# Two graph attention layers on one core: another order of the opening, and layer 1's weights in two parts

## What was changed

At the opening, the constants are loaded by ScalarE's queue, the tables are loaded earlier, row block 0's branch bits are made in two halves, signs and thresholds come later, the masks of row block 2 are unpacked quarter by quarter as the shares of row block 0 end, and row block 1's shares are spread otherwise. The next layer's features of row blocks 0 and 1 are both made within row block 3, and ScalarE's copies for them stand ahead of its flags.

In layer 1, the scale of the features comes from a bound (a row norm of the normalised input times the largest column norm of the matrix) in place of their measured maximum. Column blocks 0 to 55 get a shift of their own and their weights are made by VectorE and ScalarE during the last three row blocks of layer 0, in the memory of `s2_row`; the last 8 column blocks get the final shift. The two parts are summed in PSUM banks of their own, and for each row block two copies and one addition bring them to one scale. The first three row blocks of layer 1 start with the first part.

```diff
...
-        slots1 = [wts_neg[:, :, :].rearrange("p t c -> p (t c)").bitcast(F32)[:, g * GJ * D:(g + 1) * GJ * D]
-                  for g in range(NG)]
+
+        FIRST = NG - 1
+        TA = GJ * FIRST
+        wts_first = s2_row[:, :].bitcast(F16)[:, 0:TA * COLS].rearrange("p (t c) -> p t c", c=COLS)
+        flat_edges = edges[:, :, :].rearrange("p q c -> p (q c)").bitcast(F32)
+        flat_present = present[:, :, :].rearrange("p q c -> p (q c)").bitcast(F32)
+        slots1 = (flat_edges[:, 0:GJ * D], flat_edges[:, GJ * D:2 * GJ * D], flat_present[:, GJ * D:2 * GJ * D],
+                  codes[:, :, :].rearrange("p b c -> p (b c)").bitcast(F32))
+        y1_on_dve = (0, 1)
...
+        acc1_ps = [(bank[0], bank[1]), (bank[2], bank[3]), (bank[4], bank[5])]
...
             load_x(0)
-            sp.dma_start(h_rhs[:, 0:D], w0t).then_inc(const_in, 16)
-            sp.dma_start(ba_sb[:, :], ba.to_broadcast([P, 1])).then_inc(const_in, 16)
             load_x(1)
-            sp.dma_start(b0_row[:, :], b0.to_broadcast([P, D])).then_inc(const_in, 16)
             for c in range(2, CHUNKS):
                 load_x(c)
...
-                (b0_sb[:, :], b0_col, const_in),
+                (b0_sb[:, :], b0_col, const_in), (h_rhs[:, 0:D], w0t, w0t_in),
+                (b0_row[:, :], b0.to_broadcast([P, D]), bias_in), (ba_sb[:, :], ba.to_broadcast([P, 1]), bias_in),
             ):
                 act.dma_start(dst, src).then_inc(landed, 16)
+            act.wait_ge(dve_const, 1)
+            nc.scalar.activation(veps[:, :], sig_bias[:, 0:1], ACT.Sigmoid)
...
+            nc.scalar.activation(veps[:, :], sig_bias[:, 0:1], ACT.Exp)
             for c in range(CHUNKS - 4, CHUNKS):
                 copy_s2(c)
-                if c == CHUNKS - 4:
-                    act.wait_ge(s2_copied, 3 * CHUNKS // QUARTERS)
-                    make_signs(2, 0)
-            nc.scalar.activation(veps[:, :], sig_bias[:, 0:1], ACT.Exp)
...
             act.wait_ge(bias_ready, 1)
             nc.scalar.activation(v[:, 0, :], s12[:, :, 1], ACT.Exp, bias=cst[:, 3:4])
             nc.scalar.activation(v[:, 1, :], s12[:, :, 1], ACT.Exp, bias=cst[:, 4:5], scale=SLOPE).then_inc(exp_out, 1)
             act.wait_ge(s2_copied, CHUNKS)
+            make_signs(2, 0)
             make_signs(3, 0)
 
...
                 copy_acc(n - 1, u)
-                if n >= 3:
+                if n == 3:
+                    copy_x1T(0)
+                if n >= 4:
                     copy_x1T(n - 2, u)
                 if not last:
                     make_present(0, n + 3, u)
+                    if n == 3:
+                        copy_x1T(1)
                     make_present(1, n + 3, u)
...
-                if n == 2:
-                    copy_x1T(0)
...
+            def high_first(g):
+                if g == 0:
+                    act.wait_ge(branch_made, TILES)
+                if g in y1_on_dve:
+                    act.wait_ge(y1_dve, g + 1)
+                else:
+                    act.wait_ge(h1_in[g], 16)
+                    if g >= len(slots1):
+                        act.wait_ge(lo1, g - len(slots1) + 1)
+                    slot = slots1[g % len(slots1)].rearrange("p (j d) -> p j d", d=D)
+                    for j in range(GJ):
+                        last = nc.scalar.mul(slot[:, j, :], h1_all[:, GJ * g + j, :],
+                                             vK[:, 0, GJ * g + j:GJ * g + j + 1])
+                    last.then_inc(y1_act, 1)
+                    act.wait_ge(y1_act, g - len(y1_on_dve) + 1)
+                high_half(wts_first, slots1[g % len(slots1)], g, 1.0 / LO).then_inc(hi1, 1)
+
+            iteration(TILES - 3, last=True)
+            act.wait_ge(shifted, 1)
+            nc.scalar.activation(v[:, 0, 0:TA], s_dst[:, 0:TA], ACT.Exp, bias=top[:, 1:2]).then_inc(exp_out, 1)
+            for g in y1_on_dve:
+                high_first(g)
+            act.wait_ge(scaled, 2)
+            act.wait_ge(words_turned[1], 16 * JH)
+            high_first(2)
+            iteration(TILES - 2, last=True)
+            high_first(3)
+            high_first(4)
+            iteration(TILES - 1, last=True)
+            high_first(5)
             copy_x1T(TILES - 2)
+            high_first(6)
             copy_acc(TILES - 1)
             copy_x1T(TILES - 1)
...
+            act.wait_ge(shifted, 2)
+            nc.scalar.activation(v[:, 0, TA:TILES], s_dst[:, TA:TILES], ACT.Exp, bias=top[:, 3:4]).then_inc(exp_out, 1)
+            nc.scalar.activation(scale_first[:, :], top[:, 0:1], ACT.Exp, bias=top[:, 3:4]).then_inc(scale_made, 1)
+            act.wait_ge(y1_dve, len(y1_on_dve) + 1)
+            high_half(wts_neg, slots1[0], FIRST, 1.0 / LO).then_inc(hi1, 1)
...
+                first, rest = acc1_ps[2 if n == 2 else b]
+                nc.scalar.mul(acc[:, b, 0:COLS], first[:, 0:COLS], scale_first[:, 0:1])
+                nc.scalar.copy(acc[:, b, COLS:2 * COLS], rest[:, 0:COLS]).then_inc(acc1_copied, 1)
...
-                if c == 12:
+                if c in (10, 12):
                     dve.wait_ge(h_added, 1)
                     dve.wait_ge(s2_copied, CHUNKS // 2)
-                    make_branch(0)
-                if c == 14:
-                    make_edges_low(0)
+                    half = c // 2 - 5
+                    nc.vector.tensor_scalar(edges[:, half, :], s2_row[:, half * CH:(half + 1) * CH], thr[:, 0:1],
+                                            NEG_BYTE, ALU.is_gt, ALU.add).then_inc((branch_half, branch_made)[half], 1)
+            dve.wait_ge(branch_half, 1)
...
             def make_masks(n, u=0):
                 t, b = 2 * u + n, n % 2
                 dve.wait_ge(words_turned[b], 16 * (u + n // 2 + 1))
-                if n >= 2:
+                if n == 2:
+                    for q in range(QUARTERS - 1, -1, -1):
+                        dve.wait_ge(shares_done, 2 * (QUARTERS - q))
+                        for kind in range(2):
+                            last = unpack_quarter(words[:, b], masks[:, b, kind], 1 - kind, q)
+                    last.then_inc(masks_made, 1)
+                    return
+                if n > 2:
                     dve.wait_ge(acc_done, t - 1)
                 unpack(words[:, b], masks[:, b, 1], 0)
                 unpack(words[:, b], masks[:, b, 0], 1).then_inc(masks_made, 1)
...
-                src = acc[:, b, 0:COLS]
-                if two_branches:
-                    chained(nc.vector.tensor_tensor(total[:, :], acc[:, b, 0:COLS], acc[:, b, COLS:2 * COLS], ALU.add))
-                    src = total[:, :]
+                chained(nc.vector.tensor_tensor(total[:, :], acc[:, b, 0:COLS], acc[:, b, COLS:2 * COLS], ALU.add))
+                src = total[:, :]
...
+                step(nc.vector.scalar_tensor_tensor(k1[:, 7:8], k1[:, 5:6], k1[:, 4:5], k1[:, 6:7], ALU.mult, ALU.add))
+                step(nc.vector.tensor_scalar(k1[:, 0:1].bitcast(I32), k1[:, 7:8].bitcast(I32), 0x7F800000,
+                                             None, ALU.bitwise_and))
+                step(nc.vector.reciprocal(k1[:, 1:2], k1[:, 0:1]))
+                nc.vector.tensor_scalar(k1[:, 3:4], k1[:, 1:2], 1.0 / N, None, ALU.mult)
+                step(nc.vector.tensor_scalar(k1[:, 2:3], k1[:, 1:2], TOP, None, ALU.mult))
+
+            def largest(nth, last):
+                dve.wait_ge(h1_made, last)
+                nc.vector.tensor_reduce(top[:, 2:3], s_dst[:, 0:last], AX.X, ALU.max).then_inc(max1_in, 1)
...
                 t = 2 * u + n
                 if masked:
                     make_masks(n + 1, u)
+                if n == 2:
+                    bound_features()
+                if n == 3:
+                    finish_h1(0)
                 if coded:
                     make_edges_high(n + 2, u)
                     make_codes(n + 2, u)
-                fold_tile(fold, t - 1, 1 - n % 2, True, acc_copied, x_res_landed[(n - 1) % 2],
+                fold_tile(fold, t - 1, 1 - n % 2, cst[:, 5:6], acc_copied, x_res_landed[(n - 1) % 2],
                           16 * (u + (n - 1) // 2 + 1), stats_made)
+                for job in after:
+                    job()
                 if branched:
                     make_branch(n + 3, u)
-                if n >= 2:
-                    if n >= 3:
-                        finish_h1(n - 2, u)
+                if n >= 3:
+                    finish_h1(n - 2, u)
+                for job in beside:
+                    job()
                 normalise(t - 1, 1 - n % 2, rstd_made, x1_made, xh_stored[(n - 1) % 2],
                           16 * (u + (n - 1) // 2) if n >= 3 else None)
+                if n == 2:
+                    scale_features()
                 if branched:
                     make_edges_low(n + 3, u)
-                if n == 2:
-                    finish_h1(0)
...
+            iteration(TILES - 3, branched=False, after=(lambda: largest(1, TA),))
+            shift(1)
+            dve.wait_ge(signs_made, 2 * TILES)
```

(217 more changed lines are left out.)

171 lines of the change are left out of this document (71 added, 100 removed).

## The computation

```python
x, adj = _rec_inputs()
def _L0_gnn_ref(node_features, adjacency_matrix, W, b_W, a_vec, b_a):
    ...
    h = node_features @ W.T + b_W
    a1, a2 = (a_vec[:D_OUT], a_vec[D_OUT:])
    e = (h @ a1)[:, None] + (h @ a2)[None, :] + b_a[0]
    e = jnp.where(e > 0, e, 0.2 * e)
    scores = jnp.where(adjacency_matrix > 0, e, jnp.float32(NEG_INF))
    attention = jax.nn.softmax(scores, axis=1)
    h_prime = attention @ h
    return h_prime

def _L1_gnn_ref(X, A, W_fc, b_fc, w_att, b_att):
    ...
    H = X @ W_fc + b_fc
    d = H.shape[1]
    s_src = H @ w_att[:d]
    s_dst = H @ w_att[d:]
    scores = s_src[:, None] + s_dst[None, :] + b_att
    scores = jnp.where(A > 0, scores, jnp.float32(NEG_INF))
    alpha = jax.nn.softmax(scores, axis=1)
    return alpha @ H
x = _layernorm(x + _L0_gnn_ref(x, adj, ...), axis=-1)
x = _layernorm(x + _L1_gnn_ref(x, adj, ...), axis=-1)
return x
```

## The kernel as it stood

| | |
|---|---|
| time, median of 3 runs | 1530.94 us (1528.82 to 1531.32) |
| time of the profiled execution | 1529.17 us |
| its span | 1527.0 us |
| mean granted TensorE clock | 0.975 |
| TensorE busy | 1445.0 us, 95% |
| VectorE busy | 1213.1 us, 79% |
| ScalarE busy | 891.2 us, 58% |
| GpSimd busy | 270.9 us, 18% |
| one product of 128 x 128 by 128 x 258 | 273 ns (they overlap) |

### Profiler output for the unedited kernel

One profiled execution on the slowest core, in us unless ns is written; L12 is line 12 of the kernel. 1 busy time (PEld: TensorE's weight loads), 2 busy tenths in 40 slices (PEclk: granted clock), 3 DMA queues, 4 the chain that ended last, 5 costly groups with the idle time before them and its releaser, 6 DMA issues. The chain is left out here.

```text
span 1527.0 us, 36337 instructions
## 1 busy us (share of the span) xinstructions
PE 1445.0 (95%) x12870; PEld 1269.4 (83%) x12870; DVE 1213.1 (79%) x2779; ACT 891.2 (58%) x750; POOL 270.9 (18%) x336
## 2 busy tenths in 40 slices
PE   7676999999999999999999999993999999999998
PEld 7555888888888888888888888882888888888887
DVE  5987898888988888888998889935776666666665
ACT  6997888888888888888888888702100000000000
POOL 0001222212212212222122122104101001001001
PEclk9878999999999999999999999995999999999999
DMA  7479999999999999999999999632121211211210
GB/s 263 173 245 295 329 348 342 333 349 329 344 347 342 338 340 342 345 327 323 361 341 348 321 336 359 218 90 79 51 60 53 59 53 53 59 52 53 59 52 24
DMA packets 173877, 348.91 MB, mean 228 GB/s; under 512 B 78752, under 2 KB 124704, under 8 KB 141088
## 3 DMA queue, kind: packets, MB, share of 16 engines
q1 hardware_dynamic: 173280, 348.51, 69.6%
q10 hardware_dynamic: 576, 0.13, 0.0%
HBM read 302.45 MB, written 29.36 MB: 217 GB/s over the span
## 5 line engine op out<-in xcount | busy, mean ns | idle before, releaser
L1066 PE MATMUL psum<-wts_neg,masks 128*128 128x258 f16 x3968 | 882.2, 273 | 1.3 <-DVE masks L755 1.3
L1066 PE MATMUL psum<-wts_pos,masks 128*128 128x258 f16 x3968 | 882.2, 273 | 0.0
L465 ACT ACTIVATE present<-adj_in,sig_bias 128x2048 fp8e3<-128x2048 int32 x256 | 503.9, 1992 | 0.0
L1159 PE MATMUL psum<-wts_pos,masks 128*128 128x258 f16 x3968 | 443.7, 273 | 0.0
L1159 PEld LDWEIGHTS psum<-wts_pos,masks 128*128 128x128 fp8e4 x3968 | 386.5, 97 | 57.0
L1066 PEld LDWEIGHTS psum<-wts_neg,masks 128*128 128x128 fp8e4 x3968 | 386.0, 97 | 52.5 <-issue 1.5
L1066 PEld LDWEIGHTS psum<-wts_pos,masks 128*128 128x128 fp8e4 x3968 | 387.1, 98 | 50.0
L755 DVE TENSOR_SCALAR masks<-words 128x1024 uint16<-128x1024 uint16 x768 | 270.8, 422 | 108.5 <-PE psum L1159 44.2
L966 POOL TENSOR_TENSOR veps<-mv,eps 128x1 f32<-128x1 f32 x128 | 149.6, 1169 | 1145.6 <-DVE mv L801 1145.6
L473 ACT ACTIVATE edges<-s_row,neg_thr 128x2048 int8<-128x2048 f32 x128 | 255.3, 1994 | 66.4 <-DVE codes L670 66.4
L600 ACT COPY acc<-psum 128x258 f32<-128x258 f32 x64 | 24.0, 375 | 423.0 <-PE psum L1159 420.3
(11 more groups left out here) (119 smaller groups left out, 821.4 us busy)
## 6 DMA issues: line engine op xcount, KB each, us to landing
adj_in<-in_adj SPq DMA_DIRECT2D x256, 1024.0 KB, 6.7
words_dram<-words SPq DMA_DIRECT2D x64, 256.0 KB, 5.7
present<-words_dram SPq DMA_DIRECT2D x64, 256.0 KB, 2.6
xh_dram<-scratch SPq DMA_DIRECT2D x64, 128.0 KB, 5.8
masks<-in_x SPq DMA_DIRECT2D x16, 256.0 KB, 4.8
x_res<-in_x SPq DMA_DIRECT2D x64, 64.0 KB, 5.3
adj_in<-xh_dram SPq DMA_DIRECT2D x8, 512.0 KB, 7.1
x_res<-xh_dram SPq DMA_DIRECT2D x64, 64.0 KB, 1.8
```

The lines of the kernel that those rows point to most:

```text
L465: nc.scalar.activation(present[:, q, :].bitcast(FLAG), adj_in[:, q, :], ACT.Sigmoid, bias=sig_bias[:, 0:1], scale=64.0, saturate=False).th ...
L1066: last = nc.tensor.matmul(acc_ps[b][kind][:, 0:COLS], stationary(masks[:, b, kind], j), wts[:, j, :], start=(n == 0), stop=(n == TILES - 1))
L1159: last = nc.tensor.matmul(acc_ps[b][0][:, 0:COLS], stationary(mask1(t, b), j), wts_pos[:, j, :], start=(j == 0), stop=(j == TILES - 1))
```

## Expected

TensorE was taken to bound the kernel, with time lost at the opening and the seam: 1530.9 - 29.5 (seam) - 15 (opening) + 1 (layer 1's second copy and addition) = 1487 us, range 1478 to 1500.

## Measured

Faster: a run takes 1.7% less time than it did.

| | before | after |
|---|---|---|
| time, median | 1529.88 us (4 runs) | 1503.53 us (4 runs, 1502.29 to 1504.17) |
| ratio | | 0.9825, 95% interval 0.9810 to 0.9839 |
| span of the profiled execution | 1527.0 us | 1501.4 us |
| row block 3 of layer 0: sums copied | 161.75 us | 156.03 us |
| last row block of layer 0: sums copied | 1027.52 us | 1025.18 us |

The kernel is 26 us faster (1.75%), 17 us less than forecast and outside the range of 1478 to 1500 us. Of the 25.6 us by which the spans differ, 23.3 us lie behind layer 0 (499.5 - 476.2) and only 2.3 us before its end (1027.5 - 1025.2).

A forecast was written before the change was run, and what follows sets the result against it.

The forecast's parts named there:

- the sum (44 us): Whole kernel: 29.5 us gained at the seam and 15 us at the opening, less 1 us lost in layer 1.
- the 12.3 us for which TensorE waits for ScalarE's copy: Opening, row block 2 of layer 0: this wait of 12.3 us goes, since the copy now stands ahead of the flags.
- the lead in masks that goes: Opening: the lead the long pause gave is lost; codes to masks take 9.6 us, close to 14.4; 1 us off.
- in place of 15: Opening of layer 0: gain of 15 us from the copy's wait, loads and tables, less the lost lead.
- forecast 4 for the loads and tables: Opening: constants leave the queue of the x chunks, table load and flags move behind; 4 us of the 8.3 gained.
- The second step: Seam: the last eighth's chain fits behind about 18.5 us of products over three row blocks at once.
- 6 us were kept for waits: Seam: 6 us of the 35.5 us lost there stay, about 2 for ScalarE's delayed copy, about 4 for last rows.
- 2 where ScalarE makes weights in row block 62: Layer 0's last blocks: ScalarE, busy with weights, delays the copy of a transposed block; about 2 us kept.
- 4 at the last rows: Seam: about 4 us of waiting kept for the last normalised rows.
- forecast gain of 29.5 us: Seam between the layers: of 35.5 us lost, all but 6 us is gained, 29.5 us.
- Layer 1's second copy and addition: Layer 1, each row block: hidden except behind the last one, 1 us lost.
- The slower outcome: Layer 0: without the lead, the mask round runs slower than TensorE's block; 1 us in each of 60 gives 1547; slower 0.03.

## Looking back

### Why the prediction was wrong

**The main cause of the gain was as forecast.** The kernel before lost 35.5 us between its layers, because layer 1's weights were made while TensorE waited. With seven eighths of them made during layer 0's last three row blocks, TensorE starts layer 1 at once. The opening's edits alone gave 1522.4 us, and adding the weights in two parts 1503.5 us: 19 us of the 26 are the seam's, 7 the opening's. The direction was right, and the sum (44 us) was 17 us too high, about 8 at the opening and 9 to 10 at the seam.

**The step that failed first: the 12.3 us for which TensorE waits for ScalarE's copy of a transposed block at the opening were to go, since the copy now stands ahead of the flags.** It stands ahead of its own row block's flags, but behind those of the row block before, and ScalarE takes its queue in order. TensorE waited 9.7 us for the same copy one row block later, and then ran at a granted clock of 0.50. The Trainium skill says in "PSUM — Partial Sum Buffer", section "Engine vs sequencer instructions", that the queues of ScalarE and VectorE are strictly first in, first out; the trace agrees, since the flags of the row block before ended at 139.2 us, the two copies of sums followed, and this copy began at 139.84, 9.3 us after TensorE had stopped. Nor is the place of the copy all of it: with the products that need it moved from 8 to 50 of 64, TensorE waited 6.8 us in the next row block for normalised rows, and the time fell by only 1.5 us, 1503.5 to 1502.1, within the spread of the runs (and from 1500.5 to 1495.5 in a kernel that also had layer 1's masks earlier). As the traces read, what holds the opening is the round of masks, codes, transposing transfer and flags: the chain that ended last passes through one such transfer (9.0 us), the masks, codes and flags before this copy, and a round took 14.55 us, of which VectorE was busy for 13.1, as long as TensorE's row block of 14.43. No run made the round shorter, so that is argued and not shown. The forecast took off 1 us for the lead in masks that goes; this was the term that was mis-sized. The gain at row block 3 was 5.7 us in place of 15: 3.8 us are there before row block 0 ends (the last low half of the weights ends at 104.8, before at 108.6; forecast 4 for the loads and tables) and 1.9 us come from all the rest.

**The second step: the chain to the last eighth of layer 1's weights was to fit behind the products of the first three row blocks, and 6 us were kept for waits.** The chain does fit: its weights were ready at 1041.1, 8 us before the third row block ended. What I left out is that three row blocks taken together also end together. Their first fold could not start before 1048.1, and VectorE had the masks of the fourth row block behind this fold. TensorE waited 6.0 us for them and then lost 3.0 us to the low clock. With these masks made ahead of the fold, the same stretch was 4.4 us shorter in the trace and the kernel 3.0 us faster, 1500.5 us (and 6.6 us faster, 1502.1 to 1495.5, with layer 0's products moved as well). The waits I had kept came out near: 2.8 us for 2 where ScalarE makes weights in row block 62, and 1.5 us for 4 at the last rows. The seam lost 8.3 us up to the masks (1025.2 to 1054.9, less three row blocks of 7.15), 3.0 in clock and 2.8 in row block 62, 14.1 us where I had kept 6. So the forecast gain of 29.5 us is 21.4 us in these traces, 35.5 less 14.1. The two medians are 19 us apart, with the 0.9 us below taken off and under 2 us not accounted for.

**The rest.** Layer 1's second copy and addition cost 0.9 us behind the last row block (1501.4 - 1494.3 = 7.1 us, before 1527.0 - 1520.8 = 6.2 us) and nothing in between, as forecast (1 us): the row blocks keep their 7.15 us. The slower outcome, a lead lost in every row block, did not come: from row block 4 to 61 TensorE waits for nothing.

**What stays open.** The gains of the two edits, layer 0's products later and layer 1's masks earlier, depend on each other more than the traces explain (1.5 or 5.0 us, 3.0 or 6.6 us). Part is the clock, which fell after some waits of about 3 us and not after others. Of the 3.4 us by which the profiled executions with the masks earlier differ, without and with the later products, 1.7 and 1.5 us lie where the clock fell in one and not in the other, and only 0.2 us is there by row block 7. In the two profiled executions with the later products row block 0's sums came 2.3 to 2.5 us later than in the changed kernel's (113.1 and 113.2, not 110.7), and no run shows why. Whether an earlier transfer of the words would free the opening was not tried.

### What to carry to other kernels

When a wait is to go, ask what the awaited instruction itself stands behind in its engine's queue, and then what the next thing is that TensorE needs; where the whole round of engines and transfers takes as long as TensorE's step, the wait can move and most of the time stay, as here from 9.7 us to 6.8 us one row block later. When several tiles are worked on together to cover a chain, their ends come together too: whatever the tile after them needs has to stand ahead of their folds in the queue. And a wait can cost TensorE more than itself: behind those of 6.0, 6.8 and 9.7 us its granted clock was 0.50 or 0.51, behind those of about 3 us only in some runs.

### What the runs showed of the hardware

With its waits TensorE's granted clock fell to 0.50. Around the one of 9.7 us (130.5 to 140.1) it was 1.00 from 120 to 130, 0.63 over the next 10 us and 0.50 from 140 to 145. After the one of 6.0 us it was 0.50 from 1055 to 1060, which made a row block of 7.15 us one of 10.2. After a wait of 2.9 us one row block later, in two runs that had no wait of 6.0 us, it was 1.00 in one and 0.66 over 5 us in the other. In row block 62 of layer 0 it stayed at 1.00 after waits of 2.8 and 3.2 us and fell to 0.50 after one of 3.3 us. So the price of a wait of about 3 us varied from run to run by 1.5 to 2 us.

The transposing transfer of one row block's words, beside the loads of `adj` (324 GB/s in all between 120 and 140 us), took 9.0 us from issue to landing (115.9 to 124.8), and 7.6 us in the median of the 64. From codes to masks 8.0 to 10.6 us passed.
